# Transposes of the identity on TensorE ahead of the first tokens and the first projection

## The chip, the cores and the metric

The kernel runs on one core of a Trainium2 chip. The metric is the device time of one execution in microseconds (us); the figure of a kernel is the median of its timed runs. A profile is one further execution, recorded instruction by instruction; its span runs from the first to the last recorded instruction.

The engines are TensorE (PE; the load of its stationary operand is listed apart, as PEld), VectorE (DVE), ScalarE (ACT), GpSimd (POOL) and SyncE (SP, which issues most transfers).

## What is computed

The reference sends 16 sequences of 128 tokens with 256 features through four blocks. Cut to its frame:

```python
def _L0_xattn_ref(x, context, ...):              # _L3_xattn_ref has the same form
    h = layernorm(x, ln1_g, ln1_b)
    x = attention(h, h, a1_Wq, a1_Wk, a1_Wv, a1_Wo, a1_bo) + x
    h = layernorm(x, ln2_g, ln2_b)
    x = attention(h, context, a2_Wq, a2_Wk, a2_Wv, a2_Wo, a2_bo) + x
    h = layernorm(x, ln3_g, ln3_b)
    u, gate = jnp.split(h @ ff_Wp + ff_bp, 2, axis=-1)
    return u * jax.nn.gelu(gate, approximate=False) @ ff_Wo + ff_bo + x
...
x = _L0_xattn_ref(x, ctx_768, ...)               # self, cross, feed-forward
x = _L1_xattn_ref(x, ctx_768, mask, ...)         # masked cross-attention, 8 heads of 256
x = _L2_xattn_ref(x, ctx_768, ...)               # cross-attention
x = _L3_xattn_ref(x, ctx_768, ...)               # self, cross, feed-forward
```

Everything is f32. Attention has 16 heads of 64 (8 heads of 256 in `_L1`).

## The kernel before

The work is cut into eight phases (`KIND`, L53): self, cross, feed-forward, the attention with reassociated weights (L1), cross, self, cross, feed-forward. Each phase goes over eight groups of two sequences (`groups`, L421: the first group unrolled, six in a loop, the last two unrolled). Each engine has its own program; they meet in semaphores alone, and each engine works through its program in order. A product of two f32 matrices is made of three matmuls (`three`, L1306) over a rounded high part and a low part: of the weights WAh and WAl, of the tokens hTh and hTl.

The change lies in the opening, ahead of the first phase. What happens there, by engine:

- SP issues (L460 to L466) the first two sequences of x, the weights Wq and Wk of phase 0, the next two sequences, Wv, Wo and the rest of x.
- POOL writes the 128x128 identity `ident` (L493, L495) and counts `ident_ready` to 2.
- DVE normalises the first two sequences (`normalise_tokens(0, 0)`, L1258; the last step, L883, writes `Z`), makes the low parts of the weights' chunks 0 and 1 (L1252), the low parts of the turned tokens (L901, L904), then those of chunks 2 and 3, and goes on in `project` (L988) with the second group's norm, the low parts of chunks 4 and 5, drains of the keys (L974) and the maxima of the scores.
- ACT rounds chunks 0 and 1 of the weights (L555) as soon as Wq has landed, then takes the turned tokens out of PSUM (`turn_x_batch`, L566), rounds chunks 2 and 3, and goes on in `project` (L626): it drains the queries (L606), with chunk 4 ahead of the third drain (which needs Wv) and chunk 5 ahead of the fourth, then keys (L617), then the exponentials (L593).
- PE waits for the identity (L1700), turns the first group's tokens with four transposes (`turn_x`, L1701; L1320), each pair behind a count of `z_ready`, into the two banks psG0 and psG1. Then the phase loop begins: `free(1)` (L1730) waits until DVE has drained both banks, seven projections follow (`project`, L1349; 12 matmuls of 256 columns each, four of queries and three of keys), the first scores (`scores`, L1383, into the four banks psS0 to psS3), the eighth projection and the values. Projection k waits until the drain of projection k - 2 has freed its bank.

PSUM has eight banks: psS0 to psS3, psO0, psO1, psG0, psG1 (L289 to L291). psS3 is first written by the first scores and first read by DVE's maxima of them.

Of the kernel before, what the change touches and what calls it, by code (L numbers as in the profile page):

```python
# [33 lines left out]
P = 128  # L34
# [59 lines left out]
def attends(ph):  # L94

    return ph <= LAST and KIND[ph] in (SELF, CROSS)
# [64 lines left out]
def opening_uses(ph):  # L161

    if attends(ph) and not (ph and attends(ph - 1)):
        return 12 + PREP_USES[KIND[ph]] + (PREP_USES[KIND[ph]] if ph == 0 else 0)
    return 12 if KIND[ph] == L1 else 0


def opening_places(ph):

    return (10, 12) if KIND[ph] == CROSS else (12, 10)  # L170
# [47 lines left out]
def merges_before(ph, g):  # L218

    return 2 * norms_before(ph, 0 if KIND[ph] == L1 else g)  # L220


def build(nc, t, out):
    with ExitStack() as ctx:
        def sb(name, shape, dt=F32):
            return ctx.enter_context(nc.sbuf_tensor(name, shape, dt))
# [19 lines left out]
        ident = sb("ident", [P, P])  # L246
# [42 lines left out]
        psS = [ctx.enter_context(nc.psum_tensor(f"psS{i}", [P, 512], F32)) for i in range(4)]  # L289
# [1015 lines left out]
        def _(pe):  # L1305
# [10 lines left out]
            def turn_x_batch(ph, g, b, k, free):  # L1316
                free(k)
                pe.wait_ge(z_ready, 2 * (GROUPS * ph + g) + b + 1)
                for c in range(2):
                    ins = pe.transpose(psG[k % 2][:, c * P:(c + 1) * P], Z[:, b, c * P:(c + 1) * P], ident[:, :])  # L1320
                ins.then_inc(g_full, 1)
# [9 lines left out]
            def turn_x(ph, g, first, free):  # L1331
                for b in range(2):
                    turn_x_batch(ph, g, b, first + b, free)

            def turn_c(ph, g, first, free):
                for b in range(2):
                    turn_c_batch(ph, g, b, first + b, free)
# [11 lines left out]
            def project(ph, u, k, free, keys):  # L1349

                context = KIND[ph] == CROSS and keys
                c0 = 2 * keys
                pe.wait_ge(wa_split, wa_due(ph, c0 + 2))
                free(k)
                for f in (2 * u, 2 * u + 1):
                    ps = psG[k % 2][:, (f % 2) * GT:(f % 2 + 1) * GT]
                    for c in range(2):
                        cols = slice((c0 + c) * CH + f * P, (c0 + c) * CH + (f + 1) * P)
                        if context and c == 1:
                            pe.matmul(ps, WAh[:, cols], cTh[:, 1, :], start=False, stop=False)  # L1360
                            ins = pe.matmul(ps, WAh[:, cols], cTl[:, 1, :], start=False, stop=True)
                        else:
                            h, l = (cTh, cTl) if context else (hTh, hTl)
                            ins = three(ps, WAh[:, cols], WAl[:, cols], h[:, c, :], l[:, c, :], c == 0, c == 1)
                ins.then_inc(g_full, 1)
# [17 lines left out]
            def scores(ph, g, s):  # L1383


                if ph or s or not opens(g):
                    pe.wait_ge(exp_done, quads_before(ph, g) + 4 * s)
                for j in range(PAIR * s, PAIR * s + PAIR):
                    for b in range(2):
                        tok = slice(b * P, (b + 1) * P)  # L1390
                        for p in range(2):
                            for e in range(2):
                                rows = slice(e * HD, (e + 1) * HD)
                                at = (2 * b + p) * P
                                ins = pe.matmul(psS[2 * (j % 2) + e][:, at:at + P], Q[rows, 2 * j + p, tok],  # L1395
                                                K[rows, 2 * j + p, tok], start=True, stop=True)
                                if b and p:
                                    ins.then_inc(s_full, 1)
# [143 lines left out]
            def context_scores(g, i):  # L1542

                b, j = i // 2, i % 2
                tok = slice(b * P, (b + 1) * P)
                ps = l1_ps[i % 3]
                if i == 0:
                    pe.wait_ge(mask_ready, g + 1)
                if i == 3:
                    pe.wait_ge(exp_done, quads_before(L1PH, g) + 1)  # L1550
                pe.matmul(ps[:, :].rearrange("p (h n) -> p h n", h=4), ones_top[:, :],
                          mask_tile[:, tok].unsqueeze(1).to_broadcast([P, 4, P]),
                          start=True, stop=False, skip_group_check=True)
                for p in range(2):
                    pe.matmul(ps[:, p * GT:(p + 1) * GT], TT[:, H1 + 2 * j + p, tok],
                              cB[:, b, :, :].rearrange("p e n -> p (e n)"), start=False, stop=False, skip_group_check=True)
                    for e in range(2):
                        h = 2 * p + e
                        ins = pe.matmul(ps[:, h * P:(h + 1) * P], TT[:, 4 * j + h, tok], cA[:, tok],  # L1559
                                        start=False, stop=True, skip_group_check=True)  # L1560
                ins.then_inc(s_full, 1)
# [78 lines left out]
            def stream_by_a(u, k, free):  # L1640

                free(k)
                for m in (2 * u, 2 * u + 1):
                    for c in range(2):
                        at = c * NA + m * P
                        ins = three(psG[k % 2][:, (m % 2) * GT:(m % 2 + 1) * GT], WAh[:, at:at + P], WAl[:, at:at + P],
                                    hTh[:, c, :], hTl[:, c, :], c == 0, c == 1)
                ins.then_inc(g_full, 1)
# [48 lines left out]
                    product(n)  # L1697

            bodies = {SELF: attention, CROSS: attention, FF: mlp, L1: reassociated}
            pe.wait_ge(ident_ready, 2)  # L1700
            turn_x(0, 0, 0, lambda k: None)  # L1701
            for ph in range(len(KIND)):
                if KIND[ph] == L1:
                    first = (G_BASE[ph] - opening_uses(ph)) // 2
                    for k in (0, 1):
                        pe.wait_ge(g_drained[k], first)
                    pe.wait_ge(merged, merges_before(ph, 0))
                    products_of_weights()
                    pe.wait_ge(pre_lo, 2 * H1)
                    turn_x(ph, 0, 0, lambda k: None)  # L1710

                    def free(k):
                        pe.wait_ge(g_drained[k % 2], first + k // 2)

                    turn_c(ph, 0, 2, free)
                    free(3)
                    for u in range(6):
                        stream_by_a(u, 4 + u, free)
                    turn_x(ph, 1, 10, free)
                    pe.wait_ge(cb_zeroed, 2)  # L1720
                    pe.wait_ge(ones_ready, 3)
                    context_scores(0, 0)
                if attends(ph) and opening_uses(ph):
                    first = (G_BASE[ph] - PREP_USES[KIND[ph]] - 12) // 2

                    def free(k):
                        pe.wait_ge(g_drained[k % 2], first + k // 2)

                    if ph == 0:
                        free(1)  # L1730
                    for k in range(7):
                        project(ph, k % 4, k, free, k >= 4)
                    for k in range(2):
                        pe.wait_ge(g_drained[k], first + 3)
                    scores(ph, 0, 0)
                    project(ph, 3, 7, free, True)
                    for b in range(2):
                        values(ph, b, 0, 8 + b, free)
                    x_at, v_at = opening_places(ph)
                    if KIND[ph] == CROSS:  # L1740
                        turn_x(ph, 1, x_at, free)
                    for b in range(2):
                        values(ph, b, 1, v_at + b, free)
                    if KIND[ph] == CROSS:
                        turn_c(ph, 1, 14, free)
                    else:
                        turn_x(ph, 1, x_at, free)
                groups(pe, bodies[KIND[ph]], ph)
# [28 lines left out]
```

## Time and profile before

| | us |
|---|---|
| median of three timed runs | 2130.28 |
| lowest and highest of them | 2129.99, 2133.38 |
| the profiled execution | 2132.31 |
| its span | 2130.1 |
| PE busy in the span | 2017.8 (95%) |
| DVE, ACT, POOL busy | 1335.8, 1142.0, 566.8 |

The mean granted clock of TensorE over the span is 0.985 of full speed. How to read the rows below: the page and every answer give times in us from the start of the span unless ns is marked. A timeline's line has the start, the duration of the merged instructions, the engine, the line of the kernel, the operation, what it writes and reads, the shapes, and the count; in brackets stands the idle time of the engine before it and what ended that. Matmuls are pipelined, so their durations overlap; the distance between two starts is the pace.

### The profile page before, as it was taken

The page shows a single profiled execution, that of the slowest core. Times are in us where ns is not written, and L with a number is a line of the kernel's source. Part 1 is how long each engine was busy: PE and PEld are TensorE (multiplying, and loading weights), DVE is VectorE, ACT ScalarE, POOL GpSimd, SP SyncE. Part 2 cuts the span into 40 slices and gives each one's busy share as a digit, 9 for nine tenths or more (in the row PEclk, how much of TensorE's full clock was granted, in tenths as well). Part 3 has the DMA queues.
Part 4 walks back from the last instruction along what each step waited for, and adds up shares of the span by engine and source line. Part 5 has one row for each costly group of instructions (what it writes and reads, how often), then busy time and mean ns, then how long its engine had stood idle before and what let it go on. Part 6 is the DMA issues. An engine that isn't in the chain of part 4 may idle for free. (4 is left out here: it accounts for less than half of the span.)

```text
span 2130.1 us, 49258 instructions
## 1 busy us (share of the span) xinstructions
PE 2017.8 (95%) x17632; PEld 1855.8 (87%) x17632; DVE 1335.8 (63%) x3663; ACT 1142.0 (54%) x4102; POOL 566.8 (27%) x552
## 2 busy tenths in 40 slices
PE   7999989999989999999987999999999889999999
PEld 6999978999889977888867999889999789988899
DVE  6666666667666633444466766766666666766665
ACT  4555566565644434545454555655555655665444
POOL 1222232222334400101002222422222322224343
PEclk9999999999999999999998999999999999999999
DMA  4200001000021020000002000002000020000000
GB/s 142 85 0 0 0 7 65 11 5 10 1 99 45 0 80 6 11 5 10 6 11 85 11 10 5 1 2 85 0 0 0 6 70 6 10 5 2 11 15 15
DMA packets 37107, 49.93 MB, mean 23 GB/s; under 512 B 10369, under 2 KB 31873, under 8 KB 35713
## 3 DMA queue, kind: packets, MB, share of 16 engines
q1 hardware_dynamic: 36562, 47.20, 7.1%
q8 instruction: 72, 1.18, 0.2%
q10 hardware_dynamic: 432, 1.21, 0.2%
q14 instruction: 41, 0.34, 0.1%
HBM read 46.31 MB, written 2.10 MB: 23 GB/s over the span
## 5 line engine op out<-in xcount | busy, mean ns | idle before, releaser
L509 POOL TENSOR_TENSOR Pr<-Pr,rsum 128x512 f32<-128x512 f32 x352 | 375.6, 1077 | 1340.7 <-DVE rsum L945 1340.7
L593 ACT ACTIVATE Pr<-psS,negmax 128x128 f32<-128x128 f32 x1408 | 500.9, 398 | 142.4 <-DVE negmax L936 142.3
L1308 PE MATMUL psG<-hTh,WAh 128*128 128x256 f32 x1088 | 331.2, 304 | 42.5 <-ACT big L606 33.0
L593 ACT ACTIVATION_READ_ACCUMULATOR Pr<-psS,negmax 128x1 f32 x1408 | 334.5, 238 | 0.0
L1310 PE MATMUL psG<-hTh,WAl 128*128 128x256 f32 x1088 | 311.6, 286 | 0.0
L1309 PE MATMUL psG<-hTl,WAh 128*128 128x256 f32 x1088 | 311.2, 286 | 0.0
L950 DVE COPY big<-psS 128x512 f32<-128x512 f32 x320 | 215.7, 686 | 76.6 <-PE psS L1346 74.5
L1308 PEld LDWEIGHTS psG<-hTh,WAh 128*128 128x128 f32 x1088 | 211.6, 194 | 56.3 <-issue 23.9
L1308 PE MATMUL psO<-WBh,Oh 128*128 128x256 f32 x864 | 254.9, 295 | 0.0
L1309 PE MATMUL psO<-WBl,Oh 128*128 128x256 f32 x864 | 247.0, 286 | 0.0
L1310 PE MATMUL psO<-WBh,Ol 128*128 128x256 f32 x864 | 246.9, 286 | 0.0
L936 DVE TENSOR_REDUCE negmax<-psS 128x4 f32<-128x512 f32 x352 | 223.5, 682 | 22.2 <-PE psS L1559 16.8
L1346 PE MATMUL psS<-ident,Pr 128*128 128x128 f32 x1408 | 209.0, 276 | 8.0 <-POOL Pr L509 8.0
L1309 PEld LDWEIGHTS psG<-hTl,WAh 128*128 128x128 f32 x1088 | 212.2, 195 | 0.0
L1310 PEld LDWEIGHTS psG<-hTh,WAl 128*128 128x128 f32 x1088 | 211.4, 194 | 0.0
L1346 PEld LDWEIGHTS psS<-ident,Pr 128*128 128x128 f32 x1408 | 164.0, 141 | 31.8 <-POOL Pr L509 13.0
L954 DVE TENSOR_TENSOR Ol<-psO,Oh 128x512 fp32r<-128x512 f32 x160 | 109.3, 690 | 101.6 <-ACT Oh L600 100.9
L1395 PE MATMUL psS<-big 64*128 64x128 f32 x2560 | 168.7, 283 | 1.6 <-DVE big L950 1.6
L1309 PEld LDWEIGHTS psO<-WBl,Oh 128*128 128x128 f32 x864 | 168.6, 195 | 0.0
L1308 PEld LDWEIGHTS psO<-WBh,Oh 128*128 128x128 f32 x864 | 168.3, 195 | 0.2
L1310 PEld LDWEIGHTS psO<-WBh,Ol 128*128 128x128 f32 x864 | 168.2, 195 | 0.0
L1395 PEld LDWEIGHTS psS<-big 64*128 64x128 f32 x2560 | 153.1, 192 | 15.8 <-issue 13.2
(177 smaller groups left out, 4531.7 us busy)
## 6 DMA issues: line engine op xcount, KB each, us to landing
cRaw<-in_ctx SPq DMA_DIRECT2D x32, 192.0 KB, 2.4
raw<-in_L_xattn_Wq SPq DMA_DIRECT2D x3, 1024.0 KB, 5.0
raw<-in_L_xattn_Wo SPq DMA_DIRECT2D x3, 1024.0 KB, 11.7
raw<-in_L_xattn_a_Wq SPq DMA_DIRECT2D x2, 1024.0 KB, 5.6
raw<-in_L_xattn_a_Wo SPq DMA_DIRECT2D x2, 1024.0 KB, 14.3
cRaw<-in_ctx SPq DMA_DIRECT2D x32, 64.0 KB, 2.2
raw<-in_L_xattn_ff_Wp SPq DMA_DIRECT2D x1, 2048.0 KB, 7.7
raw<-in_L_xattn_Wq SPq DMA_DIRECT2D x1, 2048.0 KB, 7.3
```

The costliest lines, as they stand in the source:

```text
L509: pool.tensor_tensor(p4, p4, rsum[:, i % 4, :].unsqueeze(2).to_broadcast([P, 4, P]), ALU.mult).then_inc(p_ready, 1)
L593: ins = act.activation(Pr[:, i % 4, h * P:(h + 1) * P], scores[:, h * P:(h + 1) * P], ACT.Exp, bias=negmax[:, i % 4, h:h + 1], accum_out=e ...
L936: dve.reduce_max(negmax[:, i % 4, :], scores, AX_X, negate=True).then_inc(max_ready, 1)
L950: dve.tensor_copy(PA[:, i % 4, :], psS[i % 4][:, :]).then_inc(pt_ready, 1)
L954: dve.tensor_tensor(o_parts(Ol, o), psO[o % 2][:, :].rearrange("p (b n) -> p b n", b=2), o_parts(Oh, o).bitcast(F32), ALU.subtract).then_i ...
L1308: pe.matmul(ps, lh, rh, start=start, stop=False)
L1309: pe.matmul(ps, lh, rl, start=False, stop=False)
L1310: return pe.matmul(ps, ll, rh, start=False, stop=stop)
L1346: ins = pe.transpose(ps[:, h * P:(h + 1) * P], Pr[:, i % 4, h * P:(h + 1) * P], ident[:, :])
L1395: ins = pe.matmul(psS[2 * (j % 2) + e][:, at:at + P], Q[rows, 2 * j + p, tok], K[rows, 2 * j + p, tok], start=True, stop=True)
```

## The change

It adds a small helper to PE's program and two calls of it, around the first `turn_x`. The helper transposes the identity with itself into the four quarters of bank psS3 in turn. Nothing waits for these instructions and they count no semaphore; the first call stands behind the wait for the identity.

```diff
             bodies = {SELF: attention, CROSS: attention, FF: mlp, L1: reassociated}
+            def keep_busy(n):
+
+                for i in range(n):
+                    pe.transpose(psS[3][:, (i % 4) * P:(i % 4 + 1) * P], ident[:, :], ident[:, :])
+
             pe.wait_ge(ident_ready, 2)
+            keep_busy(30)
             turn_x(0, 0, 0, lambda k: None)
+            keep_busy(28)
             for ph in range(len(KIND)):
```

## Rows read from the trace of the kernel before

**Rows 1.** The page: busy us of each engine, share of the span, instructions.

```profile
PE 2017.8 (95%) x17632; PEld 1855.8 (87%) x17632; DVE 1335.8 (63%) x3663; ACT 1142.0 (54%) x4102; POOL 566.8 (27%) x552
```

**Rows 2.** Timeline of all engines, 0 to 45 us: start, duration, engine, line, operation.

```profile
1.20 0.29 POOL L495 TENSOR_SCALAR_AFFINE_SELECT ident<-ident 128x128 f32<-128x128 f32 x1 [0.24 <-POOL ident L493]
...
2.81 0.56 SPq L463 DMA_DIRECT2D raw<-in_L_xattn_a_Wv  x1
...
7.36 0.73 DVE L883 TENSOR_SCALAR Z<-X,means,rstd 128x256 f32<-128x256 f32 x2
7.49 2.00 ACT L555 ACTIVATE WAh<-raw 128x1024 fp32r<-128x1024 f32 x2 [4.02 <-DMA raw<-in_L_xattn_a_Wq]
...
9.40 1.49 ACT L566 ACTIVATE hTh<-psG,norm_cols 128x128 fp32r<-128x128 f32 x4
...
12.71 0.42 DVE L904 TENSOR_TENSOR hTl<-hTf,hTh 128x256 fp32r<-128x256 f32 x1
12.94 2.00 ACT L555 ACTIVATE WAh<-raw 128x1024 fp32r<-128x1024 f32 x2 [2.06 <-DMA raw<-in_L_xattn_a_Wk]
...
16.16 0.60 ACT L606 ACTIVATE big<-psG 128x512 f32<-128x512 f32 x1 [1.21 <-PE psG L1310]
...
19.21 1.05 ACT L555 ACTIVATE WAh<-raw 128x1024 fp32r<-128x1024 f32 x1
...
20.30 1.23 DVE L1252 TENSOR_TENSOR WAl<-raw,WAh 128x1024 fp32r<-128x1024 f32 x1 [1.56 <-ACT WAh L555]
```

**Rows 3.** Timeline of PE alone, 0 to 40 us.

```profile
7.92 1.09 PE L1320 MATMUL psG<-ident,Z 128*128 128x128 f32 x4 [7.92 <-DVE Z L883]
13.19 0.58 PE L1308 MATMUL psG<-hTh,WAh 128*128 128x256 f32 x1 [4.19 <-DVE hTl L904]
13.57 0.41 PE L1309 MATMUL psG<-hTl,WAh 128*128 128x256 f32 x1
...
19.33 0.28 PE L1309 MATMUL psG<-hTl,WAh 128*128 128x256 f32 x1
...
25.93 0.28 PE L1310 MATMUL psG<-hTh,WAl 128*128 128x256 f32 x1
26.14 2.06 PE L1395 MATMUL psS<-big 64*128 64x128 f32 x32
```

**Rows 4.** Stretches: length, PE, PEld, DVE, ACT, POOL busy (count); granted clock, DMA share, GB/s.

```profile
14.00:16.00 2.00, 2.00 (x11) 2.00 (x11) 1.97 (x2) 0.95 (x1) 0.00 (x0) 1.00 1.02 397
...
26.00:28.00 2.00, 2.00 (x34) 1.86 (x32) 1.65 (x6) 0.00 (x0) 0.00 (x0) 1.00 0.03 8
...
40.00:44.00 4.00, 3.53 (x17) 3.53 (x17) 3.93 (x12) 0.68 (x3) 3.27 (x3) 0.50 0.00 0
```

**Rows 5.** Timeline of PE alone, 36 to 48 us.

```profile
36.26 1.04 PE L1346 MATMUL psS<-ident,Pr 128*128 128x128 f32 x8
40.47 0.58 PE L1308 MATMUL psG<-hTh,WAh 128*128 128x256 f32 x1 [3.18 <-DVE hTl L904]
...
43.20 1.05 PE L1346 MATMUL psS<-ident,Pr 128*128 128x128 f32 x4
...
46.61 0.62 PE L1346 MATMUL psS<-ident,Pr 128*128 128x128 f32 x4
```

**Rows 6.** Line L1320, whole span: count, duration in ns (minimum/median/maximum), first and last start.

```profile
L1320 PE MATMUL psG<-ident,Z x256: 270/272/449, 7.9 to 2103.6; 128*128 128x128 f32 x128
```

**Rows 7.** Timeline of PE alone, 620 to 630 us.

```profile
623.59 1.09 PE L1320 MATMUL psG<-ident,Z 128*128 128x128 f32 x4 [2.99 <-DVE Z L883]
...
626.98 0.28 PE L1308 MATMUL psO<-WBh,Oh 128*128 128x256 f32 x1
```

**Rows 8.** Timeline of PE alone, 1121 to 1128 us.

```profile
1123.57 1.04 PE L1346 MATMUL psS<-ident,Pr 128*128 128x128 f32 x8
1125.59 0.36 PE L1308 MATMUL psG<-hTh,WAh 128*128 128x256 f32 x1 [0.98 <-DVE cTl L916]
```

**Rows 9.** DMA issues: what, queue, operation, count, KB each, median us from issue to landing.

```profile
raw<-in_L_xattn_a_Wv SPq DMA_DIRECT2D x1, 1024.0 KB, 13.4
```

## The prediction, made before the changed kernel was run

> **What bounds the kernel now.** I read the busy shares on the page first [rows 1]: TensorE (PE) is busy for 2017.8 of 2130.1 us, so nearly every microsecond that PE loses ends in the time. The change touches only PE's first 13 us, so the stage to read is the opening. The timeline of all engines [rows 2] shows what PE waits for there: the identity is complete at 1.20 + 0.29 = 1.49, the first normalised tokens come from VectorE at 7.36, and the last half of the split tokens (L904) ends at 12.71 + 0.42 = 13.13. PE's own timeline [rows 3] has four transposes at 7.92 and nothing else before the first projection at 13.19. PE is thus idle for some 12 of its first 13 us, and the idle time costs nothing by itself: what ends it is data.
>
> What it does cost stands in the same timeline. From 13.57 to 19.33 lie 27 steps from one matmul's start to the next, 5.76 us, so 0.213 us each; from 19.33 to 25.93 lie 55 steps of the same shape, 6.60 us, so 0.120 us each [rows 3]. The opening matmuls ran at the lower of the clock's two levels (1.2 GHz) and switched at 19.3. The column of the granted clock says 1.00 for 14 to 16 us all the same [rows 4]; the pace of the matmuls is what I trust ahead of that column's first change. The level returns later: four transposes take 1.05 us at 43.20 and 0.62 at 46.61 [rows 5], and there the column does say 0.50, for 40 to 44 us [rows 4].
>
> **The change, part by part.** It adds 58 transposes of 128x128 f32 on PE, 30 ahead of the four first transposes and 28 between them and the first projection, all into a bank that nobody reads before the scores write it at 26.14 [rows 3]. It removes nothing, adds no wait, no DMA and no work for another engine; every queue but PE's stays in its order.
>
> *Price of one.* The kernel has the same instruction at both levels of the clock. Eight took 1.04 us at 36.26 and four took 1.05 us at 43.20 [rows 5]; one alone lasts 0.27 us (median) or up to 0.45 us at the lower level [rows 6]. Pitch at the higher level: (1.04 - 0.27) / 7 = 0.11 us. At the lower: (1.05 - 0.45) / 3 = 0.20, and by the four at 7.92 [rows 3] (1.09 - 0.45) / 3 = 0.21; I take 0.21.
>
> *The first 30.* They start about 0.1 us after the identity, at 1.6 (VectorE's first tile to PE's first transpose took as little). All at the lower level they end at 1.6 + 30 x 0.21 = 7.9, just when the tokens come; if the clock rises on the way they end at 6 to 7 and PE idles about 1 us. At worst the four real transposes begin some 0.2 us late. ScalarE hides that: it is busy with the weights until 7.49 + 2.00 = 9.49 and takes up the turned tokens at 9.40 [rows 2], some 0.8 us after the first two of the four are through. Cost: 0.
>
> *The next 28.* They begin when the four are done, at 8.6 to 9.0. At the higher level they last 28 x 0.11 = 3.1 us and end at about 12, ahead of 13.19. Cost: 0. At the lower level they last 28 x 0.21 = 5.9 us, end at 14.9 and hold up the first projection by 1.7 us. So the sign hangs on one thing: whether transposes bring the clock up.
>
> *Do they?* No row shows a long run of transposes alone from a cold clock, but two stretches come near. At 623.59 PE restarts after a pause with four transposes, goes on with matmuls, and is back at the higher level at 626.98 (0.28 us from start to end, as at 19.33, where the lower level has 0.41), 3.4 us after the restart [rows 3, 7]; in the opening, matmuls alone from 13.19 needed until 19.33, 6.1 us [rows 3]. Transposes at the head did not make the return slower. And from 1123.57 to 1124.61 PE ran eight transposes, then paused for 0.98 us; the matmul at 1125.59 takes 0.36 us [rows 8], where the one behind the pause from 36.26 + 1.04 = 37.30 to 40.47 takes 0.58 [rows 5]: the clock was still up. Both speak for transposes counting as work. Bounds of the whole effect: from none at all (plus the 1.7 us of delay) to the whole slow stretch.
>
> The Trainium skill says otherwise: "TensorE: Matmul & The Clock Gate", Part 4 (PE-mode transpose), states that the full clock does not engage for transpose mode, since a transpose does not count as PE being busy in the same way. By that rule the time would be that of rival B below; the two stretches above, 3.4 us to the return with transposes at the head and no fall behind the transposes alone, speak against it.
>
> *What a warm clock is worth.* In the profiled execution 28 matmuls started at the slow pace: 28 x (0.213 - 0.120) = 2.6 us. How long a restart stays slow varies: 6.1 us here, 6.1 us again from 40.47 to 46.61 [rows 5], 3.4 us at 623.59 [rows 7]. The fast pace does the same work in 0.120 / 0.213 = 56% of the time, so 44% is saved: 1.5 us for a short one, 2.7 us for a long one. I take the middle, 2.1 us, for a median of runs.
>
> *Does it reach the end?* Behind the first matmuls PE is paced by its drains, so I walked the chain at the fast pace. Projection 0 ends at 13.19 + 12 x 0.12 = 14.6; ScalarE's drain, now at 16.16 after 1.21 us of idling for PE [rows 2], moves to about 15.1, behind its weights (12.94 + 2.00). The second runs from 16.5 to 17.1, then come chunk 4 of the weights (1.05 us, now at 19.21), a drain, chunk 5, a drain: they end near 20.4, where PE needs the last of them for projection 5 at 13.19 + 60 x 0.12 = 20.4. VectorE's split of chunk 5 (1.23 us, as chunk 4's at 20.30 [rows 2]) and its drain of projection 4, some 0.7 us, follow ScalarE's chunk 5 at 19.8 and end at 21.9, where projection 6 is due at 13.19 + 72 x 0.12 = 21.8. The scores come at about 23.4 in place of 26.14. So the chain is tight but lets 2.6 us through. Chunk 4 needs the third weight, which lands at about 2.81 + 13.4 = 16.2 us [rows 2, 9], ahead of 17.1. From there on no load that this chain needs has a fixed time: each is issued behind work that moves along. PE's pause of 3.18 us at 40.47, on VectorE's tokens [rows 5], and the fall of the clock behind it move forward too and stay.
>
> **Sum.** For the profiled execution (2132.31 us, of them 2130.1 in the span): 0 + 0 - 2.6 = 2129.7. It lies 2.0 us above the median of the three timed runs, 2130.28; against the median: 2130.28 - 2.1 = 2128.2.
>
> **The rivals.**
> *B, slower: transposes leave the clock down.* Then the 28 outlast the wait and the first projection starts at 14.9, with the same slow stretch behind it: 2130.28 + 1.7 = 2132.0. It decides at a pitch of (13.19 - 9.0) / 28 = 0.15 us; above that PE is late. For it: the run of transposes here is of an identity and has no matmul among it, which no row shows. Against it: [rows 7, 8]. Chance 0.10.
> *C, no change: the warm clock is lost again.* Either it falls in the pause between about 12 and 13.19, or the 2 us are taken back by ScalarE's drains or by a later restart that stays slow for longer. For it: the chain above has two places with a margin under 0.1 us, and the length of a slow stretch varies by 2.7 us. Against it: 1.2 us of pause is short beside the 3.18 us behind which the clock fell [rows 5]; 0.98 us at 1125.59 left it up [rows 8]. Time 2130.3, chance 0.17.
> *D, more than the sum: one of the later slow stretches goes too.* Once all is moved by 2 us, the fall after 37.30 or a later one may miss; each is worth up to 2.7 us more. 2128.2 - 2.7 = 2125.5, chance 0.08. The opposite mishap is in C.
> *E, slower by the code.* 58 transposes are 116 more instructions (load and multiply) to fetch before 13 us. The only traffic after the loads, 8 GB/s for 2 us from 26 [rows 4], is 16 KB, likely PE's code. Fetched while the loads still fill the queues it could land some us late: a stall of 13.4 us, the landing time of a weight [rows 9], would be the worst, less the work in hand; I put 4 us on it, 2132. Chance 0.03.
>
> **How the numbers follow.** The forecast (warm clock, 1.5 to 2.7 us gained, 2127.6 to 2128.8) has 0.62. The timed runs spread from 2129.99 to 2133.38 around their median, so a median may be off by 1 to 2 us either way. The range 2125.5 to 2131.5 takes in the forecast with that spread, C and D's near end, and leaves out B, E and the far end of D. A measurement of this kernel tells about 0.2%, 4.3 us, from no change; all cases but D and a bad E lie within it. So faster 0.08, same 0.88, slower 0.04: a gain that I expect to be there and that the times will hardly show.
>
> **What would show it.** In the profile after: the added transposes start at 0.20 to 0.21 us apart and change to 0.11 us before the four real ones or close to them; the first projection still starts at 13.19, now at 0.12 us a matmul; the scores come near 23.4. If it starts at 14.9 and the added transposes keep 0.21 us, B holds and my reading of the two stretches is wrong. If the first projection is fast but the scores stay at 26, the drains hold it up (C). If the scores move and the end doesn't, a later slow stretch took it back.

## The result and the profile after

| | before | after |
|---|---|---|
| median, us (17 runs each) | 2130.89 | 2137.1 |
| lowest and highest, us | 2129.38, 2136.7 | 2131.26, 2140.03 |
| profiled execution, us | 2132.31 | 2138.44 |
| its span, us; mean granted clock | 2130.1; 0.985 | 2136.3; 0.982 |

The ratio is 1.0022 with a 95% interval of 1.0013 to 1.0030: the change makes the kernel slower by about 0.2%. The ratio is taken over all runs, whose means lie 4.6 us apart; the medians lie 6.2 us apart. 2128.2 was forecast, a gain. The times of after lie in two groups, six from 2131.3 to 2133.1 and eleven from 2136.2 to 2140.0; of before, 16 of 17 lie from 2129.4 to 2133.4. The groups differ in the clock: the six have a mean granted clock of 0.983 to 0.985, the eleven one of 0.980 to 0.982. The profiled execution, 2138.44, is one of the eleven.

First the page of after, the span and the busy time of each engine as in [rows 1]:

```profile
span 2136.3 us, 49373 instructions
...
PE 2027.9 (95%) x17690; PEld 1865.9 (87%) x17690; DVE 1336.5 (63%) x3663; ACT 1142.0 (53%) x4102; POOL 567.0 (27%) x552
```

PE has 58 instructions and 10.1 us of busy time more, its loads (PEld) as much; no other engine moved by over 0.7 us. So the 6.2 us that the span grew by are in how PE goes through its program. The opening is PE's timeline of after from 0 to 50 us, to be laid beside [rows 3]:

```profile
1.55 4.89 PE L1703 MATMUL psS<-ident 128*128 128x128 f32 x30 [1.55 <-POOL ident L495]
8.04 0.76 PE L1320 MATMUL psG<-ident,Z 128*128 128x128 f32 x4 [1.60 <-DVE Z L883]
8.63 3.22 PE L1703 MATMUL psS<-ident 128*128 128x128 f32 x28
14.38 0.39 PE L1308 MATMUL psG<-hTh,WAh 128*128 128x256 f32 x1 [2.53 <-DVE hTl L904]
...
14.73 0.41 PE L1310 MATMUL psG<-hTh,WAl 128*128 128x256 f32 x1
...
18.14 0.28 PE L1308 MATMUL psG<-hTh,WAh 128*128 128x256 f32 x1
...
26.14 2.06 PE L1395 MATMUL psS<-big 64*128 64x128 f32 x32
```

The transposes did bring the clock up: 30 of them took 4.89 us, where all of them at 0.21 would have taken 6.3, and the 28 took 3.22, which is 0.11 each. They ended at 11.85. But the first projection came at 14.38 and not at 13.19, behind a pause of 2.53 us, and from its third matmul on (0.41 us) it ran at the lower level until 18.14. The scores are at 26.14, as before. Two rows of the timeline of all engines of after say why the first projection was late:

```profile
8.68 2.01 ACT L555 ACTIVATE WAh<-raw 128x1024 fp32r<-128x1024 f32 x2 [5.20 <-DMA raw<-in_L_xattn_a_Wq]
...
13.90 0.42 DVE L904 TENSOR_TENSOR hTl<-hTf,hTh 128x256 fp32r<-128x256 f32 x1
```

ScalarE's first weights landed 1.19 us later than in [rows 2] (8.68 for 7.49), and the whole chain of ScalarE and VectorE with them. That landing varies from execution to execution: in the traces of e1 to e8 below, whose loads are the same, the first of these rows starts from 7.57 to 8.31 us, before's own second trace having the 8.31. The granted clock of after (third number from the end of each row; the columns are those of [rows 4]) shows the fall (so the text calls a stretch at the lower level):

```profile
14.00:16.00 2.00, 1.62 (x8) 1.62 (x9) 1.99 (x3) 1.25 (x2) 0.00 (x0) 0.67 1.01 395
16.00:18.00 2.00, 2.00 (x12) 2.00 (x11) 1.93 (x9) 0.60 (x1) 0.00 (x0) 0.50 1.10 352
18.00:20.00 2.00, 2.00 (x18) 2.00 (x18) 0.87 (x6) 0.95 (x2) 0.00 (x0) 0.97 1.10 348
```

So in this trace the gain of the opening was lost in the opening. That would make no difference, not 6 us: the loss is behind it. Stretches of PE alone, first of before and then of after (length, PE busy and count, granted clock, DMA share, GB/s):

```profile
580.00:640.00 60.00, 52.37 (x435) 0.91 0.28 91
...
1080.00:1180.00 100.00, 81.08 (x658) 0.93 0.15 51
...
1950.00:2010.00 60.00, 51.42 (x438) 0.94 0.02 5
```

```profile
580.00:640.00 60.00, 51.99 (x424) 0.89 0.28 89
...
1080.00:1180.00 100.00, 79.30 (x605) 0.90 0.15 51
...
1950.00:2010.00 60.00, 51.85 (x452) 0.91 0.01 1
```

In these stretches, hundreds of microseconds behind the edit and in code that it does not touch, the clock is granted less. Since the clock has two levels, the time at the lower one is 2 x (1 - clock) x span: 2 x 0.015 x 2130.1 = 64 us before, 2 x 0.018 x 2136.3 = 77 us after. 3.4 of the 77 are the fall in the opening, where before's slow stretch is not in the column. The other 10 us more are worth 4.2 us by the prediction's 44%; two context loads, used at 372 and 1167 in before, take about 1.0 us longer each in after (below). By this estimate that is 6.2 together, where the clock's three digits alone leave some 2 us open in either total.

Two places close up: PE's restart behind VectorE's tokens in the last group of the fourth phase, at 1091.95 us, and behind VectorE's `Z` in the last feed-forward, at 1996.93. PE's timeline of before:

```profile
1091.95 0.39 PE L1308 MATMUL psG<-WAh,WBh 128*128 128x256 f32 x1 [2.04 <-DVE hTl L904]
1092.18 0.28 PE L1309 MATMUL psG<-WAl,WBh 128*128 128x256 f32 x1
...
1996.93 0.73 PE L1320 MATMUL psG<-ident,Z 128*128 128x128 f32 x4 [3.00 <-DVE Z L883]
1997.42 0.36 PE L1308 MATMUL psO<-WBh,Oh 128*128 128x256 f32 x1
```

The same instructions in PE's timeline of after:

```profile
1093.15 0.46 PE L1308 MATMUL psG<-WAh,WBh 128*128 128x256 f32 x1 [2.04 <-DVE hTl L904]
1093.41 0.42 PE L1309 MATMUL psG<-WAl,WBh 128*128 128x256 f32 x1
...
2001.92 1.09 PE L1320 MATMUL psG<-ident,Z 128*128 128x128 f32 x4 [2.99 <-DVE Z L883]
2002.66 0.56 PE L1308 MATMUL psO<-WBh,Oh 128*128 128x256 f32 x1
```

And the stretches behind them, of before and then of after (PE alone, columns as above):

```profile
1094.00:1096.00 2.00, 2.00 (x19) 1.00 0.00 0
...
1998.00:2000.00 2.00, 2.00 (x19) 1.00 0.03 8
```

```profile
1094.00:1096.00 2.00, 2.00 (x12) 0.50 0.00 0
...
2002.00:2004.00 2.00, 2.00 (x10) 0.50 0.00 0
```

The first pause is the same to the last digit, 2.04 us with the same releaser, and the second within 0.01. Before, the next matmul takes 0.28 us and the clock stays at 1.00, 19 matmuls in 2 us; after, it takes 0.42, the clock is at 0.50, and 12 matmuls start. What these rows have different is when the pause comes, 1.20 and 4.99 us later.

The table follows single PE instructions, each by its start in before, and says how much later (+) or earlier it starts in another trace. It is worked out from the two traces, and stands for all that is said of shifts below.

| start in before | after | e5_after_again | e7_second40 | e11_shift16 | e12_shift8 |
|---|---|---|---|---|---|
| 13.19 | +1.19 | +0.11 | +0.09 | -0.01 | +0.70 |
| 26.14 | +0.01 | -2.56 | -2.60 | -0.02 | -0.26 |
| 300.09 | -1.17 | -4.08 | -2.79 | -0.07 | -1.54 |
| 371.82 | -0.15 | -3.86 | -2.05 | -0.21 | -1.58 |
| 640.05 | +0.70 | -6.03 | -1.19 | -0.08 | -1.57 |
| 1085.05 | +1.19 | -5.94 | -0.57 | +1.04 | -1.33 |
| 1100.09 | +2.70 | -5.94 | +0.95 | +2.55 | -1.33 |
| 1160.07 | +3.99 | -5.93 | +2.22 | +2.12 | -1.46 |
| 1171.04 | +5.49 | -3.80 | +3.56 | +2.64 | -1.57 |
| 1688.58 | +5.53 | -2.50 | +3.47 | +5.13 | -1.70 |
| 1996.93 | +4.99 | -2.77 | +2.96 | +6.43 | -1.57 |
| 2100.08 | +6.13 | -0.28 | +4.19 | +8.96 | -1.55 |

In after the steps are +1.0 at 372, where a context load lands late (below), +1.5 at 1092 and +1.1 at 2001 (falls that before does not have), +1.1 behind 622 and +0.5 between 1100 and 1122 (falls that last longer), and +2.3 from 1122 to 1171, where falls come elsewhere and a second context load lands late. The falls at 42 and later give back 1.2 and 0.5.

### The profile page after: what moved, and what is told of

It reads as the page before. It is cut to its first block and busy times, and to the rows that moved or that the text cites. A ratio compares the mean times of both kernels' runs of the same rounds, so it can differ in the third digit from the quotient of the medians.

```text
span 2136.3 us, 49373 instructions
## 1 busy us (share of the span) xinstructions
PE 2027.9 (95%) x17690; PEld 1865.9 (87%) x17690; DVE 1336.5 (63%) x3663; ACT 1142.0 (53%) x4102; POOL 567.0 (27%) x552
```

## The experiments

Theory T1: the clock falls or stays behind a pause of PE according to when the pause comes. The change moves the whole program by a few microseconds, and with that other pauses meet a fall, or a fall lasts longer. T2: the added code costs (fetch, or the queue). T3: something else about early work on PE, such as a clock that was up once and fell again, costs time.

**1. One transpose early: e1_one_early.**

```diff
             pe.wait_ge(ident_ready, 2)
+            keep_busy(1)
             turn_x(0, 0, 0, lambda k: None)
```

> One transpose of the identity behind the wait for it, at about 1.6 us, and none of the other 57: PE's first work comes 6.3 us earlier than in the kernel before (7.92) and the clock is not warmed. Theory A (the moments at which the clock is set follow PE's first work, so that any early work moves them against PE's later pauses): the time goes the way of the changed kernel, 2135 to 2138, with falls of the clock near 1091 and 1998 us that the kernel before has not. Theory B (they do not follow PE's first work): as before, 2130 to 2132, first projection at 13.2 us with about 6 us of slow matmuls.

Measured: 2131.86 us, ratio 1.0003 (0.9994 to 1.0013), span 2131.1. No change. Work at 1.5 us by itself does nothing. (Its trace has one fall that before has not, at 1996.)

**2. The same number of instructions without work: e2_waits.**

```diff
-            pe.wait_ge(ident_ready, 2)
+            def idle_code(n):
+                for i in range(n):
+                    pe.wait_ge(ident_ready, 2)
+            idle_code(61)
             turn_x(0, 0, 0, lambda k: None)
+            idle_code(56)
```

> 117 waits on the identity's semaphore, met long ago, stand where the 58 transposes stood: as much code for PE to fetch, no work in its array. Theory A (early work in the array is what matters): as before, 2130 to 2132. Theory C (the code: its fetch in the loaded queues delays the first weights, which came 1.19 us later in the changed kernel's trace, 8.68 in place of 7.49, and moves everything behind): Wq lands at about 8.7 again and the time is 2134 to 2138.

Measured: 2131.73 us, ratio 1.0003 (0.9993 to 1.0012), span 2131.0. 116 more instructions of another kind, in the same places, cost nothing that can be measured, and the weights landed at 8.14, not at the 8.7 that the theory of the code expected: T2 has no support here, nor has rival E.

**3. The first 30 alone: e3_first30.** The second call is left out.

```diff
+            keep_busy(30)
             turn_x(0, 0, 0, lambda k: None)
```

> The first 30 transposes alone; the 28 behind the first tokens' transposes are left out. PE rests from about 8.7 to 13.2 us or more, 4.5 us, so the clock falls before the first projection, and the opening runs at the slow pace as in the kernel before (scores at 26 us). Theory A: the early work alone brings the later falls: 2135 to 2138. If instead the second block is at fault: 2130 to 2132.

Measured: 2131.1 us, ratio 1.0004 (0.9994 to 1.0014), span 2129.0. The clock rose in the transposes (30 in 4.97 us) and fell again at 11.4, in the pause behind the four real ones; the first projections ran slow and the scores came at 26.15, as before. A clock that was up and fell again costs nothing by itself, so T3 has no support; and here a kernel whose scores stay at 26.1 keeps the time of before.

**4. A longer second run: e4_longer.** To leave no pause ahead of the first projection even where the weights land late.

```diff
+            keep_busy(30)
             turn_x(0, 0, 0, lambda k: None)
+            keep_busy(52)
```

> 30 transposes ahead and 52 in place of 28 behind: 52 x 0.11 = 5.7 us from about 8.6, to 14.4, so that no pause is left in which the clock could fall even where the weights land late; where they land early the block holds the first projection up by about 1.2 us. The prediction's chain: all opening matmuls at 0.12 us, scores at about 24.6, 1.5 us earlier than before, and 2129 to 2130 at the end. The theory that the loss comes from later falls of the clock: scores at about 24.6 too, but 2132 to 2138 at the end, with falls near 1091 and 1998 us.

Measured: 2133.99 us, ratio 1.0017 (1.0006 to 1.0028), span 2134.3. The 52 held up the first projection, which came at 14.36; the clock stayed up and the scores came 1.53 us early. Some 1.5 us gained in the opening, and the end 4.2 us late: the clock has falls at 1091.5, 1398.7 and 1999.5 that before has not. So the loss does not need the fall in the opening of after.

**5. The change once more, twice: e5_after_again, e6_after_third.** The kernel after as it is, and one profile each.

> The changed kernel once more, for a second trace of it. If the landing of the first weights at 8.68 us in its trace was chance (others here: 7.49, 8.09, 8.14, 8.25, 8.30), it lands elsewhere now. If later falls of the clock make its slow times, then either the time is near 2137 and the falls near 1093 and 2001 us are there again, or it is near 2132 and both are gone.

> A third trace of the changed kernel, as above: 2136 to 2139 with falls of the clock near 1093 and 2001 us and some 79 us at half clock in all, or 2131 to 2133 without them and some 66 us. If the time is near 2137 and these falls are not there, the theory of the later falls is wrong.

Measured: 2132.04 and 2131.07 us, spans 2129.9 and 2128.9, granted clock 0.984 in both. In both the weights landed early (7.60 and 7.82), and PE's timeline of e5 shows the opening that was forecast:

```profile
1.55 5.94 PE L1703 MATMUL psS<-ident 128*128 128x128 f32 x30 [1.55 <-POOL ident L495]
...
8.69 3.22 PE L1703 MATMUL psS<-ident 128*128 128x128 f32 x28
13.30 0.39 PE L1308 MATMUL psG<-hTh,WAh 128*128 128x256 f32 x1 [1.39 <-DVE hTl L904]
...
13.76 0.28 PE L1308 MATMUL psG<-hTh,WAh 128*128 128x256 f32 x1
```

The fast pace from the start (0.28 us at 13.76, where [rows 3] has 0.41), and the scores at 23.57 and 23.78. In e5 the lead grew to 6.0 us at 640 (the fall behind the tokens, at 623 in before, is missing: PE restarts some 5 us earlier, and all stretches from 618 to 626 are granted 1.00), stayed there until 1160, and was lost again: 2.1 us from 1160 to 1171 (half of it a context load that lands late, half a fall that lasts longer), 1.3 by a fall at 1392 and 2.5 by one at 1993, two falls that before does not have. At the end 0.3 us are left. So one and the same kernel meets different falls from one execution to the next, and its profiled times, 2138.4, 2132.0 and 2131.1, spread with them. It is at least part of what spreads after's 17 times.

Neither trace met its expectation whole. A time near 2132 was to come without the falls near 1093 and 2001. e5 has the second of them, at 1993, and e6 has both, at 1086 and 1994, as its stretches of PE alone show (columns as above):

```profile
1088.00:1090.00 2.00, 2.00 (x12) 0.50 0.00 0
...
1994.00:1996.00 2.00, 1.62 (x8) 0.52 0.00 0
```

So these two falls by themselves do not tell the time. The total of all falls does better: at a granted clock of 0.984 e5 and e6 have some 68 us each at the lower level, and the first trace of after, at 0.982, has 77.

**6. The change with a second run that just fits: e7_second40.**

```diff
+            keep_busy(30)
             turn_x(0, 0, 0, lambda k: None)
+            keep_busy(40)
```

> 30 and 40 transposes: 40 x 0.11 = 4.4 us from 8.6 end at 13.0, so the pause ahead of the first projection is under 1.4 us wherever the weights land, and nothing is held up. Prediction's chain: the whole opening at the fast pace, scores 2.0 to 2.6 us earlier than in the kernel before. If only the opening mattered: 2128 to 2129. If a warm opening moves the later falls as in the changed kernel: 2132 to 2138 with falls near 1090 and 1998 us.

Measured: 2133.73 us, ratio 1.0015 (1.0005 to 1.0026), span 2134.3. PE goes without a pause from the 40 into the projection:

```profile
8.71 4.53 PE L1703 MATMUL psS<-ident 128*128 128x128 f32 x40
13.28 0.39 PE L1308 MATMUL psG<-hTh,WAh 128*128 128x256 f32 x1
```

Its stretches of PE alone (columns as above) behind the pauses at 1091 and 1999:

```profile
1092.00:1094.00 2.00, 2.00 (x11) 0.50 0.00 0
...
2000.00:2002.00 2.00, 2.00 (x10) 0.50 0.00 0
```

It is the best opening of all, 2.60 us won at 26.14, with a margin that the change itself lacks (the weights landed early here, at 7.57, so this trace did not need it), and still slower than before. Its falls there are those of after, with the clock at 0.50. By 1085 the lead had shrunk to 0.57 us.

**7. Before once more: e8_before_again.**

> The kernel before once more, for a second trace: opening slow for about 6 us from the first projection, no fall near 1091 and 1998 us, some 65 us at half clock, 2129 to 2133. If falls stand there and the time is the same all the same, the later falls do not make the difference.

Measured: 2131.78 us, span 2129.6, granted clock 0.985. The weights landed at 8.31, the first projection started 0.82 us late, and yet the falls are those of the first trace of before, in the same places, none at 1091 or 1998; no instruction of the table's rows is further than 0.9 us from its old place. The kernel before returns to nearly the same timeline from a late start.

**8. The pauses behind the opening filled: e9_fill_later.** The opening is that of before. Transposes of the identity go into banks that are free or about to be overwritten, ahead of the waits behind which the clock falls in the traces above. At four of the places PE also waits for a free bank, newly or earlier than before. The core of it (five more places are of the same kind, with 8 to 19 transposes each, in openings and last groups of phases):

```diff
+            def fill(bank, n):
+                for i in range(n):
+                    pe.transpose(bank[:, (i % 4) * P:(i % 4 + 1) * P], ident[:, :], ident[:, :])
...
-            def turn_c_batch(ph, g, b, k, free):
+            def turn_c_batch(ph, g, b, k, free, ahead=0):
+                free(k)
+                fill(psG[k % 2], ahead)
                 if b == 0:
                     pe.wait_ge(context_loaded, 32 * (context_preps_before(ph, g) + 1))
-                free(k)
...
+                    for k in range(2):
+                        pe.wait_ge(g_drained[k], hb)
                     for i in range(4):
+                        fill(psG[0], (0, 3, 5, 9)[i])
                         turn_probabilities(ph, g, i)
...
+                if ph == 0 and opens(g):
+                    fill(psO[0], 20)
                 pe.wait_ge(g_drained[1], hb - (KIND[proj[0]] == CROSS))
...
+                if left == 0:
+                    pe.wait_ge(o_drained, ob + 1)
+                    fill(psO[0], {0: 30, 4: 19, 5: 30}.get(ph, 0))
...
+                            turn_c_batch(*nxt, 0, p0 + k, free, {1: 26, 4: 46, 6: 32}.get(ph, 0))
...
+                    if opens(g):
+                        free(0)
+                        fill(psG[0], 19)
```

> The kernel before with its opening untouched, and transposes of the identity in PE's later pauses of about 2 us and more (behind the first group's probabilities at 37, ahead of the seventh projection in the last self-attention groups and the one ahead of them at 1394, ahead of the waits for the context at 368, 1161 and 1742, between the waits for probabilities at 586 and 1959, ahead of the tokens in the first group of each feed-forward phase at 621 and 1994, in the opening of the middle phase at 802 and its last group at 1090, in the opening at 1116 and at 1133): no pause is left in which the clock fell in any trace so far. Theory: the falls of the clock behind these pauses cost about 65 us at half clock, some 20 to 25 us of time: 2105 to 2112, hardly any stretch at half clock left, and the runs close together. Rival (the falls lie beside other waits and cost little; what makes the slow times is something else): 2128 to 2133.

Measured: 2114.3 us, ratio 0.9915 (0.9887 to 0.9944), span 2113.0. One fall is left, of 3.4 us at 1155.0. The falls did cost time, as the theory has it, but 16.7 us were gained between the medians and not the 20 to 25 that were expected.

**9. All pauses filled, the opening's too: e10_fill_all.** e9_fill_later with 30 and 40 transposes in the opening, as e7_second40 has them.

```diff
             pe.wait_ge(ident_ready, 2)
+            fill(psS[3], 30)
             turn_x(0, 0, 0, lambda k: None)
+            fill(psS[3], 40)
```

> The same with the opening of 30 and 40 transposes as well. If the later falls of the clock took back the opening's gain in the changed kernel, then with all of them gone the gain must reach the end: 2 to 2.6 us below the kernel with only the later pauses filled, 2103 to 2109, and the runs as close. If the warm opening harms in another way, the time is above that kernel's by 1 to 6 us, as in the changed kernel.

Measured: **2108.65 us**, ratio 0.9889 (0.9861 to 0.9918), span 2106.5: 22 us less than before and 28 less than after. The span and mean granted clock of the two kernels, first e9_fill_later, then e10_fill_all, and behind them three stretches of PE alone in e10_fill_all (columns as above):

```profile
core 0: 2113.0 us, clock 0.999
```

```profile
core 0: 2106.5 us, clock 1.000
```

```profile
580.00:640.00 60.00, 56.51 (x511) 1.00 0.44 128
...
1080.00:1180.00 100.00, 90.17 (x825) 1.00 0.15 51
...
1950.00:2010.00 60.00, 58.30 (x499) 1.00 0.03 10
```

The same three stretches of time had 0.91, 0.93 and 0.94 before. With no fall behind it, the gain of the opening reaches the end: e10 - e9 is -5.65 us between the medians, where 2 to 2.6 were expected, and -6.6 between the two traces. Of these 6.6 us 1.7 are the opening (e9's scores came 0.40 us earlier than before's in its trace, e10's 2.13), some 1.5 are e9's one remaining fall, and 3.4 lie where context loads land (1.2 us at 372, 1.0 at 1167, 1.2 at 1742). Why these land sooner in e10 is not shown.

**10. A shift without an opening: e11_shift16 and e12_shift8.** The opening is that of before. 16 or 8 transposes go into the opening of the fourth phase, at 818 us, into a bank that is written anew before it is read, in a place where PE runs at the full clock. The line shown is that of e11_shift16; e12_shift8 has 8.

```diff
                     for u in range(6):
                         stream_by_a(u, 4 + u, free)
+                    fill(psS[3], 16)
                     turn_x(ph, 1, 10, free)
                     pe.wait_ge(cb_zeroed, 2)
```

> The kernel before, with 16 transposes (1.8 us at 0.11) in one place alone, on PE's path in the opening of the middle phase at about 818 us, where PE is the bound: all behind moves by 1.8 us and nothing else is changed, the opening above all. Theory (whether a given pause brings the clock down hangs on where it lies against the clock's own moments, so that a mere shift brings or takes falls): a fall behind the 2.05 us pause at 1092 as in the changed kernel, in most runs, and another length or number of falls behind it: the time differs from 2130.9 + 1.8 = 2132.7 by 1 us or more, most likely up, 2134 to 2137. Rival (falls are set by the pauses alone): 2132.7, the falls of the kernel before, each 1.8 us later.

> The same with 8 transposes, a shift of 0.9 us. Theory: at this shift the pause at 1092 brings no fall; the falls behind may change in length; 2131 to 2133. Rival (pauses alone): 2130.9 + 0.9 = 2131.8. The two agree here; the pair with 16 tells: by the rival 0.9 us between the two, by the theory 2 us or more, for another 0.9 us of shift.

Measured: e11_shift16 2139.6 us, ratio 1.0039 (1.0027 to 1.0050); e12_shift8 2131.0, ratio 1.0000 (0.9988 to 1.0012). The 16 take 1.91 us, of which a part covers a pause that PE had there; at 1085 us the program is 1.04 us later, and at the end 8.96. PE's timeline of e11, and then its stretches of PE alone (columns as above):

```profile
817.60 1.91 PE L1315 MATMUL psS<-ident 128*128 128x128 f32 x16
...
1093.00 0.39 PE L1308 MATMUL psG<-WAh,WBh 128*128 128x256 f32 x1 [2.04 <-DVE hTl L904]
```

```profile
1094.00:1096.00 2.00, 2.00 (x13) 0.62 0.04 8
...
1398.00:1400.00 2.00, 0.77 (x3) 0.57 0.00 0
1400.00:1402.00 2.00, 2.00 (x11) 0.50 0.00 0
```

Behind the pause at 1091, again of 2.04 us, the clock now falls, 1.5 us behind the restart; +1.5 us. Then it falls at 1398, where before stays at 1.00, and again at 2002: +2.5 us each. Two falls that last longer, at 1692 and 1750, add 1.3. The time at the lower level is 2 x 0.021 x 2139.1 = 90 us, for 64 before. In e12_shift8 the insert moves the program by 0.2 us, from -1.55 to -1.33, and all falls behind it are those of before (clock 0.986).

What follows: 1.1 us of delay in one place, with nothing changed in the opening, cost 8.6 us in the median of ten runs, and 0.2 us cost nothing. All ten runs of e11 have a granted clock of 0.979 to 0.981, 18 of the 19 of before beside them 0.983 to 0.986. That is T1, without any early work on PE. e9 and e10 show from the other side that the falls are what costs. What e12 adds: its whole program ran 1.3 to 1.7 us *ahead* of before's from 300 us on and met the same falls. So it is not that any shift does harm. Before's timeline has room on one side, or the clock's own moments moved with it in that execution. Its trace speaks for the second: in the opening the pace changes at 17.87, 1.46 us earlier than before's 19.33, although its first projection starts 0.70 us later.

| kernel | scores against before | span | clock | median | ratio |
|---|---|---|---|---|---|
| e1, e2, e3 (slow opening) | +0.55, +0.86, +0.02 | 2131.1, 2131.0, 2129.0 | 0.984, 0.985, 0.983 | 2131.9, 2131.7, 2131.1 | 1.0003, 1.0003, 1.0004 |
| e4 and e7 (warm opening) | -1.53, -2.60 | 2134.3, 2134.3 | 0.982, 0.982 | 2134.0, 2133.7 | 1.0017, 1.0015 |
| e11 (delay at 818) | -0.02 | 2139.1 | 0.979 | 2139.6 | 1.0039 |
| e12 (8 in the same place) | -0.26 | 2128.6 | 0.986 | 2131.0 | 1.0000 |
| e9 (later pauses filled) | -0.40 | 2113.0 | 0.999 | 2114.3 | 0.9915 |
| e10 (all filled) | -2.13 | 2106.5 | 1.000 | 2108.65 | 0.9889 |

## Why the prediction was wrong

**Right: the price of one and the rise of the clock.** 0.11 us at the higher level (28 in 3.22 us); the switch came 2.9 us after the first transpose in the trace of after, and 4.5 to 6 us after it in those of e5, e6, e7 and e4. Transposes of the identity alone bring the clock up, so rival B is out. The Trainium skill ("TensorE: Matmul & The Clock Gate", Part 4, PE-mode transpose) says that transposes do not count as PE being busy in the same way; the rows [rows 7, 8] spoke against it, and the runs contradict it for these f32 transposes of 128x128: 30 of them alone changed the pace from 0.21 to 0.11 us in the trace of after, and e10_fill_all holds 1.000 over the span with nothing but transposes in its pauses. The profile lists them as MATMUL and does not tell whether they are the transpose mode that the Trainium skill means. The blocks themselves cost nothing, and e2 saw no cost of code.

**Right where the weights land early, wrong where they land late: the first projection.** "Cost: 0" and the first projection at 13.19 with a pause of 1.2 us held in e5 (13.30, 1.39 us) and e6 (13.52, 1.74 us), and there the scores came at 23.6 and 23.8 for the forecast 23.4; the chain of drains let the gain through. In the trace of after the pause was 2.53 us and the clock fell at 14.69. The step took one trace's landing time of Wq for fixed; it varies by 1.2 us among the traces, and the 28 have no margin for it. e7_second40 has that margin, won 2.60 us in the opening and is still slower than before: this step alone did not decide the sign.

**Wrong, and this decided it: "the fall of the clock behind it move forward too and stay".** This is the step that failed: all that lies behind the opening stood in the sum at nothing. The working took the falls behind 40 us for part of the program, as a wait is: moved with it, and at an unchanged price. The rows show that they are not. The same pause (2.04 us at 1092, 3.00 or 2.99 at 1997) meets a fall in one timeline and none in another that is 1 to 5 us away; and a fall that lasts 3.4 us in one place lasts 6.8 in another trace. The term that the sum set at 0 is, from 26.14 to the end, +6.1 us in the trace of after, +2.3 in e5, +1.1 in e6, +6.8 in e7, +5.7 in e4: in three of five above the 2.6 us that the opening can win, and in none below nothing. [rows 7] had a short slow stretch beside the long ones of [rows 5], and the prediction read that as a spread to average over, with 2.1 us as its middle. It was a sign that the length depends on the moment. The prediction's last sign, the scores move and the end doesn't, is what e4, e5, e6 and e7 show.

**The rivals.** C names "a later restart that stays slow for longer" and D the opposite, both as one event of up to 2.7 us. The mechanism is theirs; the size was off, since there are a dozen falls in before, and each can go either way. It is also why the range was too narrow: by the prediction's own price of up to 2.7 us each, three more or longer ones alone give 2130.3 + 3 x 2.7 = 2138.4, where the bound above was 2131.5. And the odds are not even, which the prediction took without a word: the time of before lies near the lower edge of what such shifts gave here. Five traces with a warm opening have spans of 2128.9 to 2136.3 (mean 2132.7), five with a slow one and no delay, before's two among them, 2129.0 to 2131.1 (mean 2130.2), and e11 has 2139.1.

**What stays open.** Why a slow opening holds the kernel in its favourable timeline was read from traces, not tried: e8 starts its first projection 0.82 us late and is 0.11 us late at 26.14. A slow stretch ends when the clock comes back, and what follows starts from there, so a late start can be absorbed; with a warm opening nothing sets the timeline back. Six traces bear this out (e1, e2, e3, e8, e11, e12, with a slow opening and no other pause filled ahead of 800 us): where the opening's pace changes 1.46 us earlier to 0.87 us later than before's 19.33, the program stands at 640 us off by the same, within 0.12 us, while the first projections start from 0.01 us earlier to 0.96 later. The favourable timeline is not certain either: three of before's runs beside the experiments took 2137.45, 2139.54 and 2140.73 us, at granted clocks of 0.982, 0.980 and 0.979. The share of after's runs in each of its two groups is not explained. Nor is the context load at 372: it is issued along with PE's program (361.26 before, 360.08 in after), but PE waits for it longer in after. Before and then after:

```profile
371.82 0.69 PE L1328 MATMUL psG<-ident,cRaw 128*128 128x128 f32 x2 [3.73 <-DMA cRaw<-in_ctx]
```

```profile
371.68 0.69 PE L1328 MATMUL psG<-ident,cRaw 128*128 128x128 f32 x2 [4.77 <-DMA cRaw<-in_ctx]
```

From issue to use it takes 10.6 us before and 11.6 in after; 11.9 in e5, 11.4 in e7, 10.5 and 10.3 in e8 and e3. At the next such load it is 11.8 before (issued 1154.92, used 1166.76), 12.8 in after, 12.9 in e5, but 11.6 in e10. The three traces of after are longer by 0.5 to 1.3 us at both loads, but it does not go with the warm opening as such: e9, whose opening is slow, has 11.6 and 13.0, and e10, whose opening is warm, 10.4 at the first. The runs do not show why. It is a second way in which a lead does not move along.

## What to carry to other kernels

Where PE's clock falls behind pauses, read the granted clock over the whole span and count the falls before pricing any edit: a delay of 1.1 us, some 275 us ahead of the first fall that it brought, cost 8.6 us here, and an edit of that size tells nothing of itself until the falls of both traces are laid side by side. Warming one stretch alone did not pay here; filling the pauses behind which the clock falls, with work into a free bank ahead of the wait, did, and paid most with the opening among them. Leave a margin for the spread of the loads. The times then lie closer together too: e10's four runs within 1.6 us, after's 17 within 8.8.

## What the runs showed of the hardware

- 30 f32 transposes of 128x128 with no matmul among them raise the clock 2.9 to 6 us after the first (seven traces), not at a fixed number of instructions.
- A pause of 2.04 us can bring the clock down (after and e11 at 1092) and one of 3.00 us can leave it up (before at 1997).
- A low clock in the opening may be missing from the column of the granted clock: before has 1.00 from 14 to 20 us, where its matmuls last 0.41 us until 19.33, while after, whose clock rose first, has 0.67 and 0.50 for its fall there.
- With the pauses filled, 403 transposes more and 18.2 us more of PE's busy time go with a kernel that is 22 us faster.
- A delay of 1.1 us at 818 us, and nothing else, lowers the granted clock from 0.985 to 0.979 in the trace and costs 8.6 us between the medians (e11).
